# A graph network kernel on one core: norms with a root and a reciprocal of their own, and a search's step compare as a sign on ScalarE

## The chip, the core and the metric

The kernel runs on one core of a Trainium2 chip. The metric is the device time of one execution in microseconds. Below, PE is TensorE with its matmuls and transposes, DVE is VectorE, ACT is ScalarE, POOL is GpSimd, and SP is the engine whose queue issues most DMAs.

## What is computed

Two graph layers over 50,000 nodes of 128 features and 12,500 edges, sorted by destination:

```python
# layer 0: edge attributes summed by destination, an MLP with two layer norms, residual, layer norm
agg = segment_sum(edge_attr, dst)                      # destinations without edges get 0
h = layer_norm(relu(concat([x, agg, u]) @ W1 + b1)) * g1 + be1
h = layer_norm(relu(h @ W2 + b2)) * g2 + be2
x = layernorm(x + h @ W3 + b3)
# layer 1: two SAGE convolutions, rows scaled to length 1, relu; residual, layer norm
def sage_conv(x, W_l, b_l, W_r):
    mean = segment_sum(x[src], dst) / max(count, 1)
    out = mean @ W_l.T + b_l + x @ W_r.T
    return out / max(norm(out), 1e-12)
h = relu(sage_conv(x, W_l0, b_l0, W_r0))
h = relu(sage_conv(h, W_l1, b_l1, W_r1))
x = layernorm(x + h)
```

## The kernel before

Nodes are worked in groups of 512 (128 partitions by J = 4 rows each), 98 of them, the last a short one. The first stage runs 123 groups through a pipeline written as rounds: round i does, on each engine, a piece of work for groups i, i-1, ... i-9 in an order that is written out by hand in the function `body` of that engine. A group is a node group or an edge group. While edges are about, each third group is an edge group (groups 2, 5, ... 74, 25 of them), in which the rows at the edges' destinations are worked once more with their sums; from group 75 on all are node groups. The engines meet by semaphores alone. Where the pattern repeats, six rounds form the body of a loop (`run_phase`); the first and the last rounds are written out.

What a round does for its groups, with the lines of the kernel before:

- ACT: root of the three row variances of groups i-3, i-5, i-6 (L694, 12 columns) and, in the same step, of the sage norms of group i-9 (L698, 4 columns), signalled together by `std_done`; copy of the turned x (L704); relu of the first product (L709); four relus scaled by the reciprocal norm, which make `h1` of group i-9 (L715); relu of z2 (L721, only until round 84); copy of r2 (L726); copy of the turned x1 (L731); four squares with row sums of group i-8 (L738), the sage norms squared.
- DVE: row statistics of z2 (L755); the maximum of squared norm and epsilon (L789, `var`, columns 12 to 15); one reciprocal over 16 columns (L792, `inv_done`); z2 for group i-3 (L799); row statistics of y1; relu of z2 from round 84 on (L809); v3 (L816); row statistics of v3; then, where edges are about, the running sum of edge attributes (L832), the step compare of group i-2 (L838), two comparisons of group i-3 (L842, L843) and a copy of ranks (L847).
- POOL: waits for `inv_done`, then x1 = (v3 - mean) * inverse (L900, L903) and x plus bias (L908); it also gathers rows for edge groups.
- PE: products and transposes; L661 turns z2 after DVE's statistics of y1 (`ln1_raw`), L626 turns x after ACT's copy of x1 (`x1T_done`).

The search by source finds, for each edge's source, the last edge whose destination is that source. The sorted destinations are cut into blocks of 128. `steps` holds, for each block (partition) and source (column), whether the source is at or past the block's first destination; a matmul of `steps` with the differences of neighbouring blocks (`block_high`, `block_low`) leaves in bank 7 the block that the source falls in; DVE compares it (`beside`), and small matmuls with `rank_by` add up the ranks.

The buffers xT, r1T, z2 and h1 lie in one large buffer and appear in the profile as `results`. The second stage and its instructions are as they were in both kernels.

Of the kernel before, what the change touches and what calls it, by code (L numbers as in the profile page):

```python
# [20 lines left out]
ALU = mybir.AluOpType  # L21
# [91 lines left out]
def build(nc, A, out):  # L113
# [19 lines left out]
    with ExitStack() as ctx:  # L133
        def sb(name, shape, dt=F32):
            return ctx.enter_context(nc.sbuf_tensor(name, shape, dt))
# [69 lines left out]
        pivot = sb("pivot", [P, 1])  # L205
# [85 lines left out]
        with nc.Block() as block:  # L291
            @block.sync
            def _(sp):
# [31 lines left out]
                sp.dma_start(block_prev[1:BLOCKS, :], A["dst"][0:many].rearrange(by_group, n=P)).then_inc(groups_in, 16)  # L325
                many = E // P * P
# [15 lines left out]
            def _(pool):  # L342
# [4 lines left out]
                nc.gpsimd.memset(block_now, (1 << 16) - 1)  # L347
                nc.gpsimd.memset(block_prev, (1 << 16) - 1)
# [14 lines left out]
                nc.gpsimd.memset(rank_by[:, 0, 0:1], float(P)).then_inc(consts, 1)  # L363
# [33 lines left out]
            def _(dve):  # L397
# [40 lines left out]
                dve.wait_ge(groups_in, 16 * 8)  # L438
# [6 lines left out]
                V.memset(pivot[0:1, :], 0.0)  # L445
# [37 lines left out]
        ends_ready, ends_done = sem("ends_ready"), sem("ends_done")  # L483
        x1_out = [sem(f"x1_out{s}") for s in range(3)]
# [28 lines left out]
        with nc.Block() as block:  # L513
# [171 lines left out]
            def _(act):  # L685
# [3 lines left out]
                def body(at):  # L689
                    if at.i >= 3:  # L690
                        for raw, behind in ((ln1_raw, 3), (ln2_raw, 5), (ln3_raw, 6)):
                            if S.kind(at.i - behind) is not None:
                                at.wait(act, raw, lambda i: i - behind + 1)
                        ins = nc.scalar.activation(std[:, at.i % 2, 0:12].rearrange("p (l j) -> p l j", l=3), ln_part(1 - at.i % 2, 2),  # L694
                                                   ACT.Sqrt, scale=1.0 / F, bias=eps[:, :])
# [14 lines left out]
                    n = at.i - 9  # L710
                    if S.kind(n) in NODES:
                        at.wait(act, inv_done, rounds)
                        at.wait(act, h1_out[n % 2], lambda i: stored1(i - 11, 2, NODES))
                        for j in range(J):
                            ins = nc.scalar.activation(h1[:, n % 2, j, :], bank[5 + n % 2][:, j * F:(j + 1) * F], ACT.Relu,  # L715
                                                       scale=inv[:, at.i % 2, 12 + j:13 + j])
                        ins.then_inc(h1_done, 1)
# [5 lines left out]
                    if S.kind(n) is not None:  # L723
                        at.wait(act, z2_turned, lambda i: i - 3)
                        at.wait(act, y3_ready, lambda i: i - 5)
                        nc.scalar.copy(r2[:, n % 2, :], bank[3][:, :]).then_inc(r2T_done, 1)  # L726
                    n = at.i - 7
# [15 lines left out]
            def _(dve):  # L743
# [14 lines left out]
                def body(at):  # L758
# [28 lines left out]
                    if S.kind(at.i - 9) in NODES:  # L787
                        at.wait(dve, ssq_done, lambda i: J * S.upto(i - 9, *NODES))
                        V.tensor_scalar(var[:, par, 12:16], ssq[:, (at.i - 9) % 2, :], NORM_EPS * NORM_EPS, None, ALU.max).then_inc(var_done, 1)  # L789
                    if at.i >= 3:  # L790
                        at.wait(dve, std_done, rounds)
                        V.reciprocal(inv[:, par, :], std[:, par, :]).then_inc(inv_done, 1)  # L792
                        at.wait(dve, inv_done, rounds)
                    n = at.i - 3
                    if S.kind(n) is not None:
# [5 lines left out]
                        ins.then_inc(z2_done, 1)  # L801
                    n = at.i - 2
# [8 lines left out]
                    if S.kind(n) is not None:  # L811
# [8 lines left out]
                        row_stats(at, 2, v3[:, n % 2], ln3_raw)  # L820
                    if S.kind(at.i) == "edge":
# [12 lines left out]
                    if S.kind(at.i - 2) == "edge":  # L834
                        e = ((at.i - 2) % 6) // 3
                        at.wait(dve, src_row_in[e], lambda i: 16 * ((S.upto(i - 2, "edge") + 1) // 2))
                        at.wait(dve, ranked, lambda i: S.upto(i - 2, "edge") - 1)
# [10 lines left out]
                    if at.i == RANKED:  # L848
# [4 lines left out]
                        link(V.tensor_scalar(edge_no[:, :, :], ranks[:, :, :, 0], float(-P - 1), None, ALU.add))  # L853
# [390 lines left out]
```

## Time and profile before

| | us |
|---|---|
| median of 3 runs | 1354.57 (1354.14 to 1356.06) |
| profiled execution | 1354.79 |
| its span | 1352.9 |
| first stage ends, about | 805 |
| PE busy in the span | 1138.0 (84%) |
| DVE busy | 1022.5 (76%) |
| ACT busy | 1007.7 (74%) |
| POOL busy | 835.1 (62%) |

Busy shares are means over stages that differ. The first stage has two kinds of rounds, with edges about (to round 83) and without (from 84); in a view by stretches they are to be read apart. Views used below: busy time by stretch, waits (who waited for whom), and timelines of one engine, in which a row gives start, duration, engine, line and shapes, and in brackets the idle time ahead of it.

### The profile page before, as it was taken

Reading aid. Unit: us, or ns where it says so; the run is one execution under the profiler, and the core shown is the slowest. Engines: PE = TensorE matmul, PEld = TensorE weight load, DVE = VectorE, ACT = ScalarE, POOL = GpSimd, SP = SyncE. Lnnn points to the kernel's source line nnn. Section 1 sums busy time; section 2 is a strip of 40 time slices with the busy share of each in tenths; the row PEclk is TensorE's granted clock in tenths of the full one; section 3 lists DMA queues with packets and bytes.
Section 4 is the critical chain, followed back from the end, with each engine's and each line's share of the span. In section 5 each row is a group of like instructions: output and inputs, shape, how many; then the busy total and the mean of one; then the engine's idle time right before and its main releaser. Section 6 shows DMA issues by size and latency. Waiting matters only on the chain. (4 is left out here: it accounts for less than half of the span.)

```text
span 1352.9 us, 34493 instructions
## 1 busy us (share of the span) xinstructions
PE 1138.0 (84%) x8250; PEld 945.9 (70%) x8275; DVE 1022.5 (76%) x3105; ACT 1007.7 (74%) x4051; POOL 835.1 (62%) x847
## 2 busy tenths in 40 slices
PE   1599999999999998999999949999887878899900
PEld 1378777787777877888888847888755555588700
DVE  3599999999999998899989945788655555599800
ACT  0256677766767667888888867998899999998810
POOL 1467777777777775666666647766257770017775
PEclk9999999999999999999999988999999999999955
DMA  2434444444444433444444338888899998787510
GB/s 71 157 110 145 131 147 147 132 143 134 142 147 132 149 114 125 133 141 140 143 148 145 113 117 250 275 274 271 255 295 296 299 293 260 244 286 247 166 46 30
DMA packets 139120, 236.51 MB, mean 175 GB/s; under 512 B 20138, under 2 KB 34957, under 8 KB 138920
## 3 DMA queue, kind: packets, MB, share of 16 engines
q1 hardware_dynamic: 126248, 210.84, 47.6%
q0 software_dynamic: 12800, 24.85, 6.9%
q8 instruction: 28, 0.46, 0.2%
q14 instruction: 44, 0.36, 0.1%
HBM read 140.39 MB, written 96.54 MB: 175 GB/s over the span
## 5 line engine op out<-in xcount | busy, mean ns | idle before, releaser
L900 POOL TENSOR_TENSOR x<-v,ln_raw 128x512 f32<-128x512 f32 x123 | 128.8, 1047 | 168.9 <-DVE inv L792 160.5
L1095 ACT ACTIVATE junk<-bank 128x128 f32<-128x128 f32 x592 | 194.1, 540 | 0.0
L1107 ACT ACTIVATE x<-bank,nmean,inv 128x128 f32<-128x128 f32 x392 | 187.7, 876 | 0.0
L1061 PE MATMUL bank<-wbuf,x1T 128*128 128x128 f32 x1184 | 182.3, 276 | 0.0
L1216 POOL DMA_INDIRECT out_dram<-results,out_idx x100 | 99.9, 999 | 122.9 <-DMA out_dram<-x 92.7
L1061 PEld LDWEIGHTS bank<-wbuf,x1T 128*128 128x128 f32 x1184 | 170.0, 194 | 7.4
L1095 ACT ACTIVATION_READ_ACCUMULATOR junk<-bank 128x1 f32 x592 | 173.8, 471 | 0.0
L704 ACT COPY results<-bank 128x512 f32<-128x512 f32 x123 | 72.2, 587 | 122.6 <-PE bank L626 122.6
L908 POOL TENSOR_TENSOR xb<-xg,bias 128x512 f32<-128x512 f32 x123 | 157.8, 1283 | 6.8 <-PE bank L626 6.7
L903 POOL TENSOR_TENSOR x<-x,inv 128x512 f32<-128x512 f32 x123 | 136.3, 1108 | 18.6 <-POOL x L900 16.0
L1088 ACT COPY x1T<-bank 128x512 f32<-128x512 f32 x148 | 123.4, 834 | 30.0 <-PE bank L1026 29.4
L799 DVE SCALAR_TENSOR_TENSOR results<-bank,inv,bias 128x128 f32<-128x128 f32 x492 | 138.6, 344 | 5.7
L602 PE MATMUL bank<-results,wbuf 128*128 128x512 f32 x246 | 130.4, 612 | 10.1 <-DVE aggT L832 7.2
L1204 POOL DMA_INDIRECT results<-h_table,row_idx x100 | 99.7, 997 | 61.9 <-DMA h_table<-results 31.8
L816 DVE SCALAR_TENSOR_TENSOR v<-bank,inv,xb 128x128 f32<-128x128 f32 x492 | 137.1, 341 | 1.0 <-PE bank L633 0.9
L633 PE MATMUL bank<-wbuf,r 128*128 128x128 f32 x984 | 130.2, 275 | 2.1 <-DVE v L816 1.6
L593 PE MATMUL bank<-wbuf,results 128*128 128x128 f32 x984 | 130.8, 276 | 0.0
L1071 PE MATMUL bank<-xg,identity 128*128 128x512 f32 x246 | 126.0, 594 | 2.4 <-DVE bank L1133 2.4
L878 POOL DMA_INDIRECT xg<-in_x_dram,idx_now x100 | 102.7, 1027 | 40.5 <-POOL idx_now L888 21.5
L1181 POOL DMA_INDIRECT ea<-x_table,idx_now x100 | 100.1, 1001 | 44.2 <-issue 22.6
L1026 PEld LDWEIGHTS bank<-identity,rows 128*128 128x128 f32 x592 | 74.0, 143 | 73.8 <-issue 62.2
L633 PEld LDWEIGHTS bank<-wbuf,r 128*128 128x128 f32 x984 | 119.5, 192 | 2.5 <-issue 1.8
(180 smaller groups left out, 3138.3 us busy)
## 6 DMA issues: line engine op xcount, KB each, us to landing
x_table<-x SPq DMA_DIRECT2D x122, 256.0 KB, 2.0
h_table<-results SPq DMA_DIRECT2D x122, 256.0 KB
rows<-h_table SPq DMA_DIRECT2D x122, 256.0 KB
xg<-x_table SPq DMA_DIRECT2D x122, 256.0 KB, 3.7
xg<-in_x_dram SPq DMA_DIRECT2D x97, 256.0 KB, 2.7
out_dram<-x SPq DMA_DIRECT2D x97, 256.0 KB
inv_count<-inv_line SPq DMA_DIRECT2D x27, 256.0 KB, 4.3
rows<-x_table SPq DMA_DIRECT2D x25, 256.0 KB
```

The source lines that it names most:

```text
L593: mm = pe.matmul(bank[2][:, j * F:(j + 1) * F], r1T[:, n % 3, j * F:(j + 1) * F], w2c, start=True, stop=True)
L602: mm = pe.matmul(bank[1][:, :], w1x, xT[:, n % 2, :], start=True, stop=not edge)
L633: mm = pe.matmul(bank[4][:, j * F:(j + 1) * F], r2[:, n % 2, j * F:(j + 1) * F], w3c, start=True, stop=True)
L799: ins = V.scalar_tensor_tensor(out=z2[:, n % 2, j, :], in0=bank[2][:, j * F:(j + 1) * F], scalar=inv[:, par, j:j + 1], in1=bias2[:, :], op ...
L816: ins = V.scalar_tensor_tensor(out=v3[:, n % 2, j, :], in0=bank[4][:, j * F:(j + 1) * F], scalar=inv[:, par, 4 + j:5 + j], in1=xb[:, n % 3 ...
L900: Q.tensor_tensor(x1[:, n % 3], v3[:, n % 2], on_rows(ln_part(1 - at.i % 2, 1)[:, 2]), ALU.subtract).then_inc(x1_centred, 1)
L903: Q.tensor_tensor(x1[:, n % 3], x1[:, n % 3], on_rows(inv[:, at.i % 2, 8:12]), ALU.mult).then_inc(x1_done, 1)
L908: Q.tensor_tensor(xb[:, n % 3], xg[:, n % 6], bias3[:, :, :], ALU.add).then_inc(xb_done, 1)
L1061: mm = pe.matmul(zb[:, j * F:(j + 1) * F], x1T[:, n % 2, j * F:(j + 1) * F], wr, start=False, stop=j == J - 1 and k not in EDGES)
L1071: pe.matmul(bank[2 + n % 6][:, :], identity[:, :], xg[:, n % 6].rearrange("p j f -> p (j f)"), start=False, stop=True, skip_group_check=Tr ...
L1095: nc.scalar.activation(junk[:, j, :], bank[2 + n % 6][:, j * F:(j + 1) * F], ACT.Square, accum_out=ssq[:, n % 2, j:j + 1]).then_inc(ssq_re ...
L1107: ins = nc.scalar.activation(to[:, j, :], bank[2 + n % 6][:, j * F:(j + 1) * F], ACT.Identity, bias=nmean[:, at.i % 2, j:j + 1], scale=inv ...
```

## The change

1. The sage norms get a root (`norm_done`) and a reciprocal (`norm_inverted`) of their own. The maximum on DVE goes behind z2. The root of 4 columns on ACT goes behind the relu of the first product. The reciprocal of 4 columns on DVE goes behind the row statistics of v3. The scaled relus that make h1 on ACT go behind the copy of r2, and wait for that reciprocal. The first root and reciprocal have 12 columns.
2. `steps` is made on ACT as the sign of source plus `below`, where `below` is 0.5 minus the block's first destination, so it is 1 or -1 in place of 1 or 0. It stands at the head of the round, behind the root of 12. The block differences are halved, the half of the padding value is added back in the two comparisons, which thereby become scalar_tensor_tensor, and weights and offsets of the rank sum change to match. One row more is loaded into `block_prev` at the start, and two halvings and one 128x1 operation are added to the set-up.

The core of the diff:

```diff
@@ scalar engine, first stage
-                        ins = nc.scalar.activation(std[:, at.i % 2, 0:12]..., ln_part(1 - at.i % 2, 2),
-                                                   ACT.Sqrt, scale=1.0 / F, bias=eps[:, :])
-                        if S.kind(at.i - 9) in NODES:
-                            at.wait(act, var_done, lambda i: nodes(i - 9))
-                            ins = nc.scalar.activation(std[:, at.i % 2, 12:16], var[:, at.i % 2, 12:16], ACT.Sqrt)
-                        ins.then_inc(std_done, 1)
+                        nc.scalar.activation(std[:, at.i % 2, 0:12]..., ln_part(1 - at.i % 2, 2),
+                                             ACT.Sqrt, scale=1.0 / F, bias=eps[:, :]).then_inc(std_done, 1)
+                    n = at.i - 2
+                    if S.kind(n) == "edge":
+                        e = (n % 6) // 3
+                        at.wait(act, src_row_in[e], lambda i: 16 * ((S.upto(i - 2, "edge") + 1) // 2))
+                        at.wait(act, ranked, lambda i: S.upto(i - 2, "edge") - 1)
+                        nc.scalar.activation(steps[:, :], src_row[:, e, :], ACT.Sign, bias=below[:, :]).then_inc(steps_done, 1)
...
-                    n = at.i - 9
-                    if S.kind(n) in NODES:
-                        at.wait(act, inv_done, rounds)
-                        at.wait(act, h1_out[n % 2], lambda i: stored1(i - 11, 2, NODES))
-                        for j in range(J):
-                            ins = nc.scalar.activation(h1[:, n % 2, j, :], ...)
-                        ins.then_inc(h1_done, 1)
+                    if S.kind(at.i - 9) in NODES:
+                        at.wait(act, var_done, lambda i: nodes(i - 9))
+                        nc.scalar.activation(std[:, at.i % 2, 12:16], var[:, at.i % 2, 12:16], ACT.Sqrt).then_inc(norm_done, 1)
...
                         nc.scalar.copy(r2[:, n % 2, :], bank[3][:, :]).then_inc(r2T_done, 1)
+                    n = at.i - 9
+                    if S.kind(n) in NODES:
+                        at.wait(act, norm_inverted, lambda i: nodes(i - 9))
+                        at.wait(act, h1_out[n % 2], lambda i: stored1(i - 11, 2, NODES))
+                        for j in range(J):
+                            ins = nc.scalar.activation(h1[:, n % 2, j, :], ...)
+                        ins.then_inc(h1_done, 1)
@@ vector engine, first stage
+                    if at.i >= 3:
+                        at.wait(dve, std_done, rounds)
+                        V.reciprocal(inv[:, par, 0:12], std[:, par, 0:12]).then_inc(inv_done, 1)
+                        at.wait(dve, inv_done, rounds)
...
                     if S.kind(at.i - 9) in NODES:
                         at.wait(dve, ssq_done, lambda i: J * S.upto(i - 9, *NODES))
                         V.tensor_scalar(var[:, par, 12:16], ...).then_inc(var_done, 1)
-                    if at.i >= 3:
-                        at.wait(dve, std_done, rounds)
-                        V.reciprocal(inv[:, par, :], std[:, par, :]).then_inc(inv_done, 1)
-                        at.wait(dve, inv_done, rounds)
...
                         row_stats(at, 2, v3[:, n % 2], ln3_raw)
+                    if S.kind(at.i - 9) in NODES:
+                        at.wait(dve, norm_done, lambda i: S.upto(i - 9, *NODES))
+                        V.reciprocal(inv[:, par, 12:16], std[:, par, 12:16]).then_inc(norm_inverted, 1)
...
-                    if S.kind(at.i - 2) == "edge":
-                        ...
-                        V.tensor_scalar(steps[:, :], src_row[:, e, :], pivot[:, 0:1], None, ALU.is_ge).then_inc(steps_done, 1)
...
-                        V.tensor_tensor(beside[:, 0, :], bank[7][:, :], src_row[:, e, :], ALU.is_le)
-                        V.tensor_tensor(beside[:, 1, :], bank[7][:, :], src_row[:, e, :], ALU.is_equal).then_inc(compared, 1)
+                        V.scalar_tensor_tensor(out=beside[:, 0, :], in0=bank[7][:, :], scalar=HALF_PAD, in1=src_row[:, e, :],
+                                               op0=ALU.add, op1=ALU.is_le)
+                        V.scalar_tensor_tensor(out=beside[:, 1, :], in0=bank[7][:, :], scalar=HALF_PAD, in1=src_row[:, e, :],
+                                               op0=ALU.add, op1=ALU.is_equal).then_inc(compared, 1)
```

The order of ACT's instructions in a round with nodes alone, before, from the scaled relus of h1 (L715) to the next round's relu of y1 (L709); L738 are the squares, L694 and L698 the two roots (REGISTER_ALU rows compute the value of a wait in the loop):

```order
L715 ACTIVATE results<-bank,inv 128x128 x4
L726 COPY r<-bank 128x512
L73 REGISTER_ALU
L731 COPY x1T<-bank 128x512
L73 REGISTER_ALU
L738 ACTIVATE junk,ssq<-bank 128x128 x4
L694 ACTIVATE std<-ln_raw,eps 128x12
L698 ACTIVATE std<-var 128x4
L73 REGISTER_ALU
L704 COPY results<-bank 128x512
L709 ACTIVATE results<-bank,b_col 128x512
```

The same place after the change, where L702 and L723 are the roots, L715 and L720 the copy of x and the relu of y1, L732 the copy of r2, L738 the scaled relus of h1, L745 the copy of x1 and L752 the squares:

```order
L738 ACTIVATE results<-bank,inv 128x128 x4
L73 REGISTER_ALU
L745 COPY x1T<-bank 128x512
L73 REGISTER_ALU
L752 ACTIVATE junk,ssq<-bank 128x128 x4
L702 ACTIVATE std<-ln_raw,eps 128x12
L73 REGISTER_ALU
L715 COPY results<-bank 128x512
L720 ACTIVATE results<-bank,b_col 128x512
L723 ACTIVATE std<-var 128x4
L732 COPY r<-bank 128x512
L738 ACTIVATE results<-bank,inv 128x128 x4
```

h1 now stands behind the copy of r2 and directly ahead of the copy of x1 and the squares, and the root of 4 columns stands inside the round.

DVE in a round with nodes alone, before, from the maximum (L789) to the next maximum; L755 are row statistics, of y1, v3 and z2 in turn:

```order
L789 TENSOR_SCALAR var<-ssq 128x4
L792 RECIPROCAL inv<-std 128x16
L799 SCALAR_TENSOR_TENSOR results<-bank,inv,bias 128x128 x4
L73 REGISTER_ALU
L755 BN_STATS ln_raw<-bank 128x6 x2
L809 TENSOR_SCALAR results<-results 128x512
L816 SCALAR_TENSOR_TENSOR v<-bank,inv,xb 128x128 x4
L755 BN_STATS ln_raw<-v 128x6 x2
L755 BN_STATS ln_raw<-results 128x6 x2
```

After the change, with L803 and L837 the two reciprocals, L810 z2, L815 the maximum, L823 the relu of z2, L830 v3 and L769 the statistics:

```order
L803 RECIPROCAL inv<-std 128x12
L810 SCALAR_TENSOR_TENSOR results<-bank,inv,bias 128x128 x4
L815 TENSOR_SCALAR var<-ssq 128x4
L769 BN_STATS ln_raw<-bank 128x6 x2
L823 TENSOR_SCALAR results<-results 128x512
L830 SCALAR_TENSOR_TENSOR v<-bank,inv,xb 128x128 x4
L769 BN_STATS ln_raw<-v 128x6 x2
L837 RECIPROCAL inv<-std 128x4
L769 BN_STATS ln_raw<-results 128x6 x2
```

The maximum moved from ahead of the reciprocal to behind z2, and a second reciprocal stands behind the statistics of v3. ACT has two table loads in the whole program before and two after.

## Rows read from the trace of the kernel before

**Rows 1.** Busy time by stretch; busy us (instructions) of each engine, clock, DMA share, GB/s.
```profile
600.00:700.00 100.00, 100.00 (x782) 89.69 (x781) 90.84 (x310) 85.53 (x325) 63.86 (x54) 1.00 0.44 145
```
**Rows 2.** Waits, 100 to 500 us: total us, times, longest.
```profile
PE bank L661 <- DVE ln_raw L755: 21.8, 22, 1.1
DVE inv L792 <- ACT std L698: 11.4, 42, 0.3
```
**Rows 3.** Timeline of DVE, an edge period: start us, duration us, line, operation.
```profile
320.43 0.77 DVE L755 BATCH_NORM_STATS2 ln_raw<-v 128x6 f32<-128x256 f32 x2
...
323.06 0.25 DVE L792 RECIPROCAL inv<-std 128x16 f32<-128x16 f32 x1 [0.27 <-ACT std L698]
...
326.20 0.77 DVE L755 BATCH_NORM_STATS2 ln_raw<-v 128x6 f32<-128x256 f32 x2
326.89 1.03 DVE L838 TENSOR_SCALAR steps<-src_row,pivot 128x512 bf16<-128x512 int32 x1
...
328.52 0.23 DVE L792 RECIPROCAL inv<-std 128x16 f32<-128x16 f32 x1
...
331.63 0.77 DVE L755 BATCH_NORM_STATS2 ln_raw<-v 128x6 f32<-128x256 f32 x2
332.44 1.28 DVE L832 TENSOR_TENSOR_SCAN aggT<-same,aggT,bank 128x512 f32<-128x512 f32 x1
...
335.91 0.25 DVE L792 RECIPROCAL inv<-std 128x16 f32<-128x16 f32 x1 [0.27 <-ACT std L698]
```
**Rows 4.** Timeline of ACT in the same period.
```profile
321.31 0.28 ACT L738 ACTIVATE junk<-bank 128x128 f32<-128x128 f32 x1
...
324.52 1.15 ACT L715 ACTIVATE results<-bank,inv 128x128 f32<-128x128 f32 x4
325.52 0.66 ACT L721 ACTIVATE results<-results 128x512 f32<-128x512 f32 x1
...
326.51 0.64 ACT L731 COPY x1T<-bank 128x512 f32<-128x512 f32 x1
327.09 0.31 ACT L694 ACTIVATE std<-ln_raw,eps 128x12 f32<-128x12 f32 x1
```
**Rows 5.** Timelines of DVE, rounds with nodes alone.
```profile
563.27 0.41 DVE L809 TENSOR_SCALAR results<-results 128x512 f32<-128x512 f32 x1
...
748.79 0.25 DVE L792 RECIPROCAL inv<-std 128x16 f32<-128x16 f32 x1 [0.27 <-ACT std L698]
...
750.79 0.41 DVE L809 TENSOR_SCALAR results<-results 128x512 f32<-128x512 f32 x1
...
752.28 0.77 DVE L755 BATCH_NORM_STATS2 ln_raw<-v 128x6 f32<-128x256 f32 x2
...
754.30 0.25 DVE L792 RECIPROCAL inv<-std 128x16 f32<-128x16 f32 x1 [0.27 <-ACT std L698]
...
756.30 0.78 DVE L809 TENSOR_SCALAR results<-results 128x512 f32<-128x512 f32 x1
```
**Rows 6.** Timeline of ACT, a round with nodes alone.
```profile
746.68 0.59 ACT L731 COPY x1T<-bank 128x512 f32<-128x512 f32 x1
747.16 0.29 ACT L738 ACTIVATE junk<-bank 128x128 f32<-128x128 f32 x1
...
748.17 0.35 ACT L694 ACTIVATE std<-ln_raw,eps 128x12 f32<-128x12 f32 x1
```
**Rows 7.** Timelines of POOL, rounds with nodes alone.
```profile
563.34 1.24 POOL L903 TENSOR_TENSOR x<-x,inv 128x512 f32<-128x512 f32 x1 [0.18 <-POOL x L900]
...
750.80 1.30 POOL L903 TENSOR_TENSOR x<-x,inv 128x512 f32<-128x512 f32 x1 [0.18 <-POOL x L900]
...
755.75 1.04 POOL L903 TENSOR_TENSOR x<-x,inv 128x512 f32<-128x512 f32 x1
```
**Rows 8.** Timeline of DVE, second stage.
```profile
861.89 0.17 DVE L1121 TENSOR_SCALAR var<-ssq 128x4 f32<-128x4 f32 x1 [0.71 <-ACT junk L1095]
861.97 0.69 DVE L1133 SCALAR_TENSOR_TENSOR bank<-bank,inv 128x512 f32<-128x512 f32 x1
```

More of the change, by code:

```diff
@@ L204, in build @@
         block_high, block_low = [sb(c, [P, P], BF16) for c in ("block_high", "block_low")]
-        pivot = sb("pivot", [P, 1])
+        pivot, below = sb("pivot", [P, 1]), sb("below", [P, 1])
+        PAD = (1 << 16) - 1
+        HALF_PAD = PAD / 2
         steps = sb("steps", [P, G], BF16)
@@ L325, in _ @@
                 sp.dma_start(block_prev[1:BLOCKS, :], A["dst"][0:many].rearrange(by_group, n=P)).then_inc(groups_in, 16)
+                sp.dma_start(block_prev[BLOCKS:BLOCKS + 1, 0:BTAIL], A["dst"][many:E].rearrange(one_row, a=1)).then_inc(groups_in, 16)
                 many = E // P * P
@@ L346, in _ @@
                 nc.gpsimd.memset(prev_g, -2)
-                nc.gpsimd.memset(block_now, (1 << 16) - 1)
-                nc.gpsimd.memset(block_prev, (1 << 16) - 1)
+                nc.gpsimd.memset(block_now, PAD)
+                nc.gpsimd.memset(block_prev, PAD)
                 nc.gpsimd.memset(next_l, -1).then_inc(prep_p, 1)
@@ L362, in _ @@
                 pool.wait_ge(prep_p, 4)
-                nc.gpsimd.memset(rank_by[:, 0, 0:1], float(P)).then_inc(consts, 1)
+                nc.gpsimd.memset(rank_by[:, 0, 0:1], P / 2).then_inc(consts, 1)
                 nc.gpsimd.memset(rank_by[:, 1, 0:1], 1.0).then_inc(consts, 1)
@@ L435, in _ @@
                     link(V.tensor_tensor(bias3[:, j, :], bank[3][:, F:2 * F], brow[:, 1, :], ALU.add))
[L438 removed]
+                dve.wait_ge(groups_in, 16 * 9)
                 V.tensor_tensor(same_g, dst_g, prev_g, ALU.is_equal).then_inc(same_ready, 1)
@@ L444, in _ @@
                     link(V.tensor_tensor(to[:, :], block_cut, block_cut2, ALU.subtract))
-                V.memset(pivot[0:1, :], 0.0)
+                    V.tensor_scalar(to[:, :], to[:, :], 0.5, None, ALU.mult)
+                link(V.memset(pivot[0:1, :], 0.0))
+                V.tensor_scalar(below[:, :], pivot[:, :], -1.0, 0.5, ALU.mult, ALU.add)
                 dve.wait_ge(dst_in, 16 * 6)
@@ L483, in build @@
         ends_ready, ends_done = sem("ends_ready"), sem("ends_done")
+        norm_done, norm_inverted = sem("norm_done"), sem("norm_inverted")
         x1_out = [sem(f"x1_out{s}") for s in range(3)]
@@ L726, in body @@
                         nc.scalar.copy(r2[:, n % 2, :], bank[3][:, :]).then_inc(r2T_done, 1)
+                    n = at.i - 9
[3 more added lines that the diff above has]
+                        for j in range(J):
+                            ins = nc.scalar.activation(h1[:, n % 2, j, :], bank[5 + n % 2][:, j * F:(j + 1) * F], ACT.Relu,
+                                                       scale=inv[:, at.i % 2, 12 + j:13 + j])
+                        ins.then_inc(h1_done, 1)
                     n = at.i - 7
@@ L801, in body @@
                         ins.then_inc(z2_done, 1)
+                    if S.kind(at.i - 9) in NODES:
+                        at.wait(dve, ssq_done, lambda i: J * S.upto(i - 9, *NODES))
+                        V.tensor_scalar(var[:, par, 12:16], ssq[:, (at.i - 9) % 2, :], NORM_EPS * NORM_EPS, None, ALU.max).then_inc(var_done, 1)
                     n = at.i - 2
@@ L833, in body @@
                                              0.0 if at.i < 3 else aggT[:, 1 - e, G - 1:G], ALU.mult, ALU.add).then_inc(agg_done, 1)
-                    if S.kind(at.i - 2) == "edge":
-                        e = ((at.i - 2) % 6) // 3
-                        at.wait(dve, src_row_in[e], lambda i: 16 * ((S.upto(i - 2, "edge") + 1) // 2))
-                        at.wait(dve, ranked, lambda i: S.upto(i - 2, "edge") - 1)
-                        V.tensor_scalar(steps[:, :], src_row[:, e, :], pivot[:, 0:1], None, ALU.is_ge).then_inc(steps_done, 1)
                     if S.kind(at.i - 3) == "edge":
@@ L851, in body @@
                         link(V.tensor_scalar(fsel[:, 0], ranks[:, :, :, 1], 0.0, None, ALU.is_gt))
-                        link(V.tensor_scalar(edge_no[:, :, :], ranks[:, :, :, 0], float(-P - 1), None, ALU.add))
+                        link(V.tensor_scalar(edge_no[:, :, :], ranks[:, :, :, 0], float(P * P // 2 - P - 1), None, ALU.add))
                         for k, bits in enumerate((P - 1, G - P, -G)):
```

8 lines of the change are left out of this document (2 added, 6 removed).

## The prediction

> **What bounds the kernel now.** I first read the busy shares by stretch: where the first stage has nodes alone, TensorE (PE) is busy all the time, VectorE (DVE) 91%, ScalarE (ACT) 86%, with the clock granted in full [rows 1]. The second stage is touched by no line of the diff, so only the first stage (up to about 805 us) is counted. Then the waits between 100 and 500 us, where edges are about, a stretch of 64 rounds or some 21 periods of three rounds: PE waits 21.8 us for DVE's row statistics, about 1.0 a period, and DVE waits 11.4 us for ACT's root, 0.27 in each of 42 rounds [rows 2]. PE's own work thus fills all but a few per cent there too, and ACT seems to have room. But a share of busy time says nothing about order: ACT and DVE hand small results to each other in every round, so I read their timelines, first a period with an edge group [rows 3, 4], then a round with nodes alone [rows 5, 6].
>
> I name a round i by i mod 3. Edge groups enter in rounds ≡2. A node's norms are treated nine rounds after it enters, so in rounds ≡0 and ≡1 while edges are about, and in every round from 84 on.
>
> **What the change removes.** (a) The step compare on DVE (L838): 1.03 [rows 3], one for each of the 25 edge groups. (b) DVE's wait for the second root: squares, maximum, root of 4, reciprocal of 16 stood in one line, 0.27 a round [rows 2]. (c) The comparison against block starts becomes a scalar_tensor_tensor of the same 128x512; I cost it at nothing, since one of that form takes 0.69 [rows 8], and it stands in a part of the period where DVE isn't the last by this change's own reckoning (below, round ≡2 to ≡0); at 0.05 more each it would be 2 us in all, which the range takes in.
>
> **What it adds.** The Sign on ACT is 128x512 from SBUF. The nearest ACT row is the relu of z2, as large and from SBUF, 0.66 [rows 4]; I take that, between 0.48 (the copy of x1 until its follower starts, [rows 6]) and 1.03 (the DVE form, [rows 3]). It stands ahead of the copy of x, for which ACT waits for PE anyway, and neither of its ends is on the loop below. So it costs nothing on the path; if that cover were gone it would be 0.66 x 25 = 16 us.
>
> The order of instructions is what matters. Now ACT does in a round: root of 12, (Sign), copy of x, relu of y1, root of 4, (relu of z2), copy of r2, **then the four scaled relus that make h1**, copy of x1, four squares; the next round begins with the root of 12. And DVE does: statistics of z2, reciprocal of 12, z2, maximum, statistics of y1, (relu), v3, statistics of v3, **then the reciprocal of 4** that h1 waits for. Queued behind the waiting h1 on ACT are the copy of x1, the squares and the next round's root of 12; DVE waits for that root before it can make the next z2. Before, h1 waited for a reciprocal at the head of DVE's round and had its 1 us done while DVE was at work. Now two stretches that ran side by side follow each other: DVE from the reciprocal of 12 to the reciprocal of 4, then ACT from h1 to the root of 12.
>
> **Rounds with nodes alone.** Before, reciprocal to reciprocal is 748.79 to 754.30 = 5.51 [rows 5]. After, the loop is
> - DVE: reciprocal to the statistics of v3, 748.79 to 752.28 = 3.49; the maximum put between, 0.08 (start to start 861.89 to 861.97, [rows 8]; its own 0.17 is the upper bound); the statistics themselves hold DVE 0.69 (326.20 to 326.89, [rows 3]); reciprocal of 4 and the hand-over 0.22 (an estimate between the 0.17 of the maximum of 4 [rows 8] and the 0.25 of the reciprocal of 16 [rows 5], with 0.04 behind it). 4.48.
> - ACT: h1 1.00 (324.52 to 325.52, [rows 4]); copy of x1 0.48 (746.68 to 747.16), squares 1.01 (747.16 to 748.17), root of 12 0.35, hand-over 0.04 [rows 6]. 2.88.
>
> Together 7.36, which is 1.85 more. PE has 5.5 of work at most in such a round and can't be the bound at 7.36. The relu of z2 moved to DVE marks these rounds: there are 42 (84 to 125), so **42 x 1.85 = 77.7 us**.
>
> **Periods with an edge.** Into round ≡1: before, statistics of v3 at 320.43, reciprocal at 323.06, 2.63 [rows 3]. After, h1 can begin when the copy of r2 lets it, at 321.31 [rows 4], which PE sets; the reciprocal of 4 would be ready at 320.43 + 0.69 + 0.22 = 321.34, earlier still by what DVE gained before. Then h1 1.00, squares 1.01, root 0.35, hand-over 0.04: 323.71. +0.65. In round ≡1 the maximum: +0.08. Into round ≡2: before 326.20 to 328.52 = 2.32. After 0.69 + 0.22 + 1.00 + 0.58 (copy of x1 to root, 326.51 to 327.09, [rows 4]) + 0.31 + 0.04 = 2.84. +0.52, less the 0.12 for which the scan stood idle behind the statistics (331.63 + 0.69 to 332.44, [rows 3]). Here the compare is gone, and its room is filled by the wait: what was to be the gain is hidden. Into round ≡0: no h1 stands in round ≡2, so DVE is free of the maximum and root and could be 0.4 earlier (335.91, [rows 3]); but PE's work from the scan on to its transpose, which sets the copy of r2, is as long as before, so that gives nothing. Sum +1.13 a period. The first h1 is in round 9, node rounds start at 84: 25 periods, **25 x 1.13 = 28.3 us**.
>
> **A lock between DVE and GpSimd (POOL).** In the rounds with nodes alone DVE's relu (L809, SBUF to SBUF) starts at 750.79 and takes 0.41 while POOL's multiply (L903) starts at 750.80 and takes 1.30 [rows 5, 7]. Six rounds from the end of that part the relu starts 0.55 behind the multiply: it takes 0.78 and ends at 757.08, 0.29 after the multiply's end at 756.79 (755.75 + 1.04); the multiply takes its plain 1.04 [rows 5, 7]. So who comes first works and the other stands still. Now the maximum goes ahead of the relu and shifts it 0.08, while the multiply hangs on the reciprocal as before. The lead was 0.01 here and 0.07 at 563.27 [rows 5, 7]. Where POOL gets ahead, the relu ends 0.29 after a multiply that runs from +2.01 to +3.05, at +3.34 rather than at +2.00 + 0.08 + 0.41 = +2.49: 0.85 a round. I count it for 18 of the 36 rounds that run as a loop (the last six have the multiply ahead already, and it ends before it matters): **15.3 us**. None of them is the lower bound, all 36 the upper, 30.6.
> The Trainium skill, "SBUF — State Buffer", section "Who interferes with whom", has this as its rule: whichever of the two engines issues first gets the shared pair of ports for the whole instruction and the other fully blocks; by that rule the trace agrees, and a shift of a few hundredths is enough to turn the order round.
>
> **Ends.** The fill (rounds 4 and 7) loses two compares, at most 2 us, I take -1. The six last rounds, with less on DVE, lengthen by between nothing and 1.85 each; I take +3.
> Sum 77.7 + 28.3 + 15.3 + 2 = 123.3 on the profiled execution's 1354.8, which is also the median of the runs within 0.3: **1478 us**, slower.
>
> **Rivals.**
> 1. All 36 rounds lose the lock: 1478 + 15 = 1493. Speaks for it: the lead is 0.01 where the shift is 0.08. Against: where the lead is 0.07 the relu may keep it. Chance 0.16.
> 2. Only the node rounds lengthen; in the edge periods removed work and new wait cancel (the compare's 1.03 and the 0.27 waits are paid back somewhere that I take as PE's): 1478 - 28 = 1450. Chance 0.14.
> 3. Faster. The mechanism: ACT comes to h1's place later than the reciprocal of 4, and has h1, squares and root done before DVE wants the root; then DVE's relief is real and PE loses its 1.0 a period of waiting [rows 2], 25 us, while node rounds stay PE's: 1330. It decides when the copy of r2 starts over a microsecond later than DVE's statistics of v3, with 2.5 us of DVE work still ahead of the reciprocal. In the rows the reciprocal follows 2.63 and 2.32 after those statistics, and ACT alone needs 2.4 and 1.9 from h1 on. Chance 0.04, and 0.02 that gains and losses cancel within 0.2%.
> 4. The clock: with 5.5 of work in 7.4 us PE idles a quarter of each round, and if the granted clock fell to 1.2 GHz PE's node rounds would go to some 10 us, over 1550. The trace has 1.00 granted in this stage [rows 1]. Chance 0.03.
> 5. The Sign doesn't share a table with the root, and each change of function costs a load. The compiled order has two loads before and two after, so no. Chance 0.01.
> The Trainium skill, "ScalarE: Activation LUTs", section "What ACT_TABLE_LOAD costs", puts a switch to another set at 2.66 us; 50 switches would be 133 us by that figure, and none is in this case's order.
>
> **Numbers.** Forecast as above, with the lock in none to two thirds of the rounds: chance 0.60, own range 1460 to 1490. The bounds: none of the lock and rival 2 give about 1435, all of it with 0.4 more a period 1503. 8 in 10 lie from 1450 to 1502. A measurement of this kernel can tell 0.2% from no change: faster by more 0.04, within 0.02, slower 0.94.
>
> **What would show it.** Right: waits of DVE's reciprocal of 12 for ACT's root of 12 of over 2 us in node rounds and over 1 us in rounds ≡1 and ≡2; waits of ACT's h1 for DVE's reciprocal of 4; reciprocal to reciprocal 7.4 (or 8.2 with the lock) in node rounds and periods near 19.9; relu durations near 1.3 where the lock was lost; PE at 75% between 550 and 800 us. Wrong: node rounds at 5.5, or the first stage ending near 800 us.

## The result, and the profile after

| | before | after |
|---|---|---|
| median of the runs, us | 1355.32 | 1512.44 (1511.32 to 1513.6) |
| ratio | 1 | 1.1157 (1.1138 to 1.1177) |
| span of the profiled execution | 1352.9 | 1510.5 |
| reciprocal to reciprocal in node rounds, mean of rounds 84 to 125 | 5.53 | 8.16 |
| period of three rounds with edges, mean of rounds 9 to 84 | 18.49 | 20.12 |
| last reciprocal of the first stage starts at | 804.43 | 959.53 |

Slower, by more than forecast: 157 us rather than 123. The time lies 22 us beyond the prediction's own range (1460 to 1490) and 10 us beyond the wider one, in which it put 8 of 10 chances (1450 to 1502). Of the 157.6 us that the span grew by, 155.1 lie in the first stage.

The busy time by stretch in the kernel after (stretch, its length, then busy us and instructions of PE, weight loads, DVE, ACT, POOL, then clock, DMA share, GB/s), against [rows 1]:

```profile
300.00:400.00 100.00, 86.36 (x651) 71.91 (x655) 83.05 (x260) 67.38 (x218) 69.23 (x69) 1.00 0.41 127
...
700.00:800.00 100.00, 72.20 (x523) 60.09 (x523) 71.12 (x221) 56.70 (x217) 42.25 (x37) 1.00 0.29 97
```

No engine is near full any more in the node rounds, PE at 72% where it was at 100. Busy shares that fall together, with no engine and no DMA at its limit (DMA share 0.29), are what a ring of waits would leave; the next view names it. The clock stayed granted in full (1.00 in both stretches).

The waits from 650 to 850 us, some 24 node rounds of the kernel after (total, times, longest). L803 is the reciprocal of 12, L702 the root of 12, L738 are the relus of h1, L837 the reciprocal of 4, L723 the root of 4, L815 the maximum:

```profile
DVE inv L803 <- ACT std L702: 55.7, 24, 2.4
ACT results L738 <- DVE inv L837: 35.0, 25, 1.4
...
PE bank L669 <- DVE ln_raw L769: 30.0, 24, 1.3
PE bank L634 <- ACT x1T L745: 25.6, 24, 1.1
ACT std L723 <- DVE var L815: 21.1, 24, 1.0
```

DVE waits for ACT 2.3 us a round and ACT for DVE 1.4: the ring that the prediction described. Before, the first of these was 0.27 [rows 2] and the second wasn't there.

One such round on DVE in the kernel after (start, duration, line, operation, and in brackets the idle time ahead), for [rows 5]:

```profile
761.65 0.23 DVE L803 RECIPROCAL inv<-std 128x12 f32<-128x12 f32 x1 [2.28 <-ACT std L702]
...
762.96 0.58 DVE L815 TENSOR_SCALAR var<-ssq 128x4 f32<-128x4 f32 x1
763.45 0.75 DVE L769 BATCH_NORM_STATS2 ln_raw<-bank 128x6 f32<-128x256 f32 x2
...
764.12 0.89 DVE L823 TENSOR_SCALAR results<-results 128x512 f32<-128x512 f32 x1
...
764.93 1.11 DVE L830 SCALAR_TENSOR_TENSOR v<-bank,inv,xb 128x128 f32<-128x128 f32 x4
766.08 0.76 DVE L769 BATCH_NORM_STATS2 ln_raw<-v 128x6 f32<-128x256 f32 x2
766.76 0.16 DVE L837 RECIPROCAL inv<-std 128x4 f32<-128x4 f32 x1
...
769.93 0.23 DVE L803 RECIPROCAL inv<-std 128x12 f32<-128x12 f32 x1 [2.36 <-ACT std L702]
```

The same round on ACT, for [rows 6]:

```profile
767.03 1.14 ACT L738 ACTIVATE results<-bank,inv 128x128 f32<-128x128 f32 x4 [1.43 <-DVE inv L837]
768.05 0.60 ACT L745 COPY x1T<-bank 128x512 f32<-128x512 f32 x1
768.51 0.32 ACT L752 ACTIVATE junk<-bank 128x128 f32<-128x128 f32 x1
...
769.53 0.37 ACT L702 ACTIVATE std<-ln_raw,eps 128x12 f32<-128x12 f32 x1
```

And on POOL, for [rows 7]:

```profile
762.47 1.05 POOL L914 TENSOR_TENSOR x<-v,ln_raw 128x512 f32<-128x512 f32 x1 [4.53 <-DVE inv L803]
763.69 1.04 POOL L917 TENSOR_TENSOR x<-x,inv 128x512 f32<-128x512 f32 x1 [0.18 <-POOL x L914]
```

Two things are to be seen. The ring: reciprocal of 12, reciprocal of 4 at 766.76, h1 at 767.03, root of 12 at 769.53, reciprocal of 12 at 769.93. ACT's part, from h1 on, is 2.90, against 2.88 forecast. And the lock, twice over: the maximum of 128x4 begins at 762.96 and ends at 763.54, just when POOL's subtraction ends (762.47 + 1.05 = 763.52). It holds DVE for 0.49 and not 0.08. This pushes the relu to 764.12, far behind POOL's multiplication (763.69), for whose end at 764.73 it waits: 0.89 long and not 0.41. Both are the lock that the prediction describes for the relu alone.

An edge period on DVE in the kernel after, for [rows 3]; L849 is the scan:

```profile
340.45 0.77 DVE L769 BATCH_NORM_STATS2 ln_raw<-v 128x6 f32<-128x256 f32 x2
...
343.82 0.23 DVE L803 RECIPROCAL inv<-std 128x12 f32<-128x12 f32 x1 [1.80 <-ACT std L702]
...
345.12 0.52 DVE L815 TENSOR_SCALAR var<-ssq 128x4 f32<-128x4 f32 x1
345.56 0.75 DVE L769 BATCH_NORM_STATS2 ln_raw<-bank 128x6 f32<-128x256 f32 x2
...
347.37 0.77 DVE L769 BATCH_NORM_STATS2 ln_raw<-v 128x6 f32<-128x256 f32 x2
...
350.10 0.23 DVE L803 RECIPROCAL inv<-std 128x12 f32<-128x12 f32 x1 [1.25 <-ACT std L702]
...
354.03 1.28 DVE L849 TENSOR_TENSOR_SCAN aggT<-same,aggT,bank 128x512 f32<-128x512 f32 x1
...
357.08 0.21 DVE L803 RECIPROCAL inv<-std 128x12 f32<-128x12 f32 x1
...
358.47 0.66 DVE L815 TENSOR_SCALAR var<-ssq 128x4 f32<-128x4 f32 x1
359.05 0.75 DVE L769 BATCH_NORM_STATS2 ln_raw<-bank 128x6 f32<-128x256 f32 x2
```

Piece by piece against before: statistics of v3 to reciprocal, into round ≡1, 3.37 (2.63); on to the next statistics of v3 3.55 (3.14); into round ≡2 2.73 (2.32); on to the scan 3.93 (3.92); scan to reciprocal 3.05 (3.47). The two turns with an h1 cost 0.74 and 0.41. The maximum costs 0.44 and 0.58, start to start, where it meets POOL's subtraction, here too. The 0.42 by which the scan is sooner followed by the reciprocal is the gain that the prediction had seen and counted as hidden: in the sixth piece, from that reciprocal to the statistics of v3 that close the period, 0.54 go again (357.08 to 360.85 after, 335.91 to 339.14 before).

### The profile page after: what moved, and what is told of

It reads as the page before. It is cut to its first block and busy times, and to the rows that moved or that the text cites. A ratio compares the mean times of both kernels' runs of the same rounds, so it can differ in the third digit from the quotient of the medians.

```text
span 1510.5 us, 34667 instructions
## 1 busy us (share of the span) xinstructions
PE 1166.8 (77%) x8250; PEld 951.4 (63%) x8275; DVE 1043.5 (69%) x3181; ACT 1022.2 (68%) x4076; POOL 833.7 (55%) x847
## 5 line engine op out<-in xcount | busy, mean ns | idle before, releaser
L922 POOL TENSOR_TENSOR xb<-xg,bias 128x512 f32<-128x512 f32 x123 | 164.4, 1337 | 7.5 <-PE bank L634 7.4
L1230 POOL DMA_INDIRECT out_dram<-results,out_idx x100 | 99.6, 996 | 123.3 <-DMA out_dram<-x 93.1
L738 ACT ACTIVATE results<-bank,inv 128x128 f32<-128x128 f32 x392 | 112.1, 369 | 76.3 <-DVE inv L837 75.8
L803 DVE RECIPROCAL inv<-std 128x12 f32<-128x12 f32 x129 | 28.9, 224 | 189.6 <-ACT std L702 189.6
L669 PE MATMUL bank<-identity,results 128*128 128x128 f32 x492 | 77.1, 279 | 106.6 <-ACT results L727 53.4
L732 ACT COPY r<-bank 128x512 f32<-128x512 f32 x123 | 72.1, 586 | 124.0 <-PE bank L669 123.9
L1102 ACT COPY x1T<-bank 128x512 f32<-128x512 f32 x148 | 123.3, 833 | 31.9 <-PE bank L1040 30.8
L810 DVE SCALAR_TENSOR_TENSOR results<-bank,inv,bias 128x128 f32<-128x128 f32 x492 | 138.5, 344 | 5.8
L715 ACT COPY results<-bank 128x512 f32<-128x512 f32 x123 | 75.5, 613 | 97.7 <-PE bank L634 97.7
L917 POOL TENSOR_TENSOR x<-x,inv 128x512 f32<-128x512 f32 x123 | 128.2, 1043 | 18.6 <-POOL x L914 16.1
L830 DVE SCALAR_TENSOR_TENSOR v<-bank,inv,xb 128x128 f32<-128x128 f32 x492 | 136.5, 337 | 1.7 <-PE bank L641 1.5
L669 PEld LDWEIGHTS bank<-identity,results 128*128 128x128 f32 x492 | 54.1, 141 | 122.6 <-issue 60.7
```

The lines of the kernel that those rows point to most:

```text
L669: mm = pe.transpose(bank[3][:, j * F:(j + 1) * F], z2[:, n % 2, j, :], identity[:, :])
L810: ins = V.scalar_tensor_tensor(out=z2[:, n % 2, j, :], in0=bank[2][:, j * F:(j + 1) * F], scalar=inv[:, par, j:j + 1], in1=bias2[:, :], op ...
L830: ins = V.scalar_tensor_tensor(out=v3[:, n % 2, j, :], in0=bank[4][:, j * F:(j + 1) * F], scalar=inv[:, par, 4 + j:5 + j], in1=xb[:, n % 3 ...
L922: Q.tensor_tensor(xb[:, n % 3], xg[:, n % 6], bias3[:, :, :], ALU.add).then_inc(xb_done, 1)
L1230: Q.indirect_dma_start(out=out, out_offset=bass.IndirectOffsetOnAxis(ap=out_idx[:, g, j:j + 1], axis=0), in_=results[:, g, j, :], in_offse ...
```

## The experiments

The theory on test is the **order theory**: the loss comes from a ring of two hand-overs in each round, DVE's reciprocal of 4 to ACT's h1, and ACT's root of 12, queued behind h1, copy and squares, to DVE's reciprocal of 12. Its rivals: the Sign's load on ACT; a VectorE that is slower by itself; and beside both the **lock theory** for what the forecast missed. The edits are given in short form.

### e1 and e2: each half of the change alone

```diff
 e1, against the kernel after: the norms part undone
-  root 12; [Sign]; copy x; relu y1; root 4; relu z2; copy r2; h1; copy x1; squares
+  root 12; root 4; [Sign]; copy x; relu y1; h1; relu z2; copy r2; copy x1; squares
 e2, against the kernel after: the Sign part undone
-  nc.scalar.activation(steps[:, :], src_row[:, e, :], ACT.Sign, bias=below[:, :])
+  V.tensor_scalar(steps[:, :], src_row[:, e, :], pivot[:, 0:1], None, ALU.is_ge)
```

> The change with its norms part undone: maximum, roots of 12 and 4 and one reciprocal of 16 in a line as before, h1 behind the relu of y1; the Sign on ScalarE, the comparisons and weights as changed. Order theory (the second hand-over between VectorE and ScalarE, with h1 ahead of the squares and the next root, makes the whole loss): this is the kernel before but for 25 compares that lay beside TensorE's work, so 1345 to 1358 us. Rival (the Sign on ScalarE, 0.77 us ahead of the copy of x, does a good part of the loss): over 1390 us.

> The change with its Sign part undone (compare on VectorE, plain comparisons, old weights). Order theory: the compare on VectorE lies inside the wait for ScalarE's root, so 1505 to 1518 us, within 7 us of the changed kernel. Rival (the Sign does part): under 1480 us.

e1: 1356.93 us, ratio 1.0007 (0.9997 to 1.0017), and the same periods as before (18.49 and 5.53). e2: 1513.14 us, ratio 1.1157 (1.1135 to 1.1179). The norms part makes the whole loss, and the Sign part makes no difference in either setting: 25 instructions taken off the engine that is busy over 90% of the time, and nothing gained. The reason differs with the setting. In the old order the compare stood ahead of a scan for which DVE has to wait for PE as soon as it comes earlier. Without the compare (e1) the turn into round ≡2 takes 1.35 and not 2.32, but the scan then comes 4.90 behind the reciprocal and not 4.02 (medians), and waits 0.49 to 0.71 for PE's transpose of the edge attributes (L679) in nearly every period:

```profile
332.83 1.28 DVE L846 TENSOR_TENSOR_SCAN aggT<-same,aggT,bank 128x512 f32<-128x512 f32 x1 [0.60 <-PE bank L679]
```

In the changed order the compare lies inside DVE's wait for the root: in e2 that wait is 0.85 where it is 1.25 in the kernel after, and the turn is 2.74 long in both.

### e3: h1 behind the squares

```diff
-  copy r2; h1; copy x1; squares; (next round) root 12
+  copy r2; copy x1; squares; h1; (next round) root 12
```

> The changed kernel with the four scaled relus of h1 moved behind the squares on ScalarE, nothing else. Order theory: the copy of x1 (0.47) and the squares (1.01) leave the loop; node rounds go from 8.24 to about 6.7 us, 42 of them 63 us less, edge periods lose 0.45 (only the copy of x1, since in the other round the copy of r2 and the squares come ahead in either order), 11 us less: about 1437 us. If the loop were VectorE's alone (locks, longer instructions), the place of h1 would not matter: 1505 to 1515 us.

1450.62 us, ratio 1.0704 (1.0679 to 1.0729). Node rounds took 6.69, edge periods 20.02. Timeline of e3, both engines:

```profile
707.41 0.16 DVE L837 RECIPROCAL inv<-std 128x4 f32<-128x4 f32 x1
...
707.68 1.14 ACT L751 ACTIVATE results<-bank,inv 128x128 f32<-128x128 f32 x4
...
708.70 0.32 ACT L702 ACTIVATE std<-ln_raw,eps 128x12 f32<-128x12 f32 x1
...
709.06 0.23 DVE L803 RECIPROCAL inv<-std 128x12 f32<-128x12 f32 x1 [0.83 <-ACT std L702]
```

The squares were done while DVE was at v3 and its statistics, and 1.47 us a node round went, the length of copy and squares. So the place of h1 in ACT's queue makes this part of the loss, and not work on either engine. In the edge periods I expected 0.45 less and only 0.1 came. They are of two kinds: of the 16 from round 24 to 72, nine took 19.7 to 19.9, against 20.2 to 20.6 in the kernel after, and seven took 21.3 to 21.5, in which DVE waits for PE's products ahead of v3 and of the scan. Why PE comes late in these seven stays open.

### e4: the maximum back at its old place

```diff
+  V.tensor_scalar(var[:, par, 12:16], ssq[...], NORM_EPS * NORM_EPS, None, ALU.max)
   V.reciprocal(inv[:, par, 0:12], std[:, par, 0:12])
   z2
-  V.tensor_scalar(var[:, par, 12:16], ssq[...], NORM_EPS * NORM_EPS, None, ALU.max)
```

> The changed kernel with the maximum of squared norm and epsilon put back ahead of the reciprocal of 12, where GpSimd is idle; the two roots and two reciprocals stay apart. Lock theory (the small maximum stands still until GpSimd's subtraction ends, 0.49 start to start rather than 0.08, and pushes the relu behind GpSimd's multiplication): node rounds in the loop fall by 0.8 to 0.9 us, relu back to 0.41, 36 of them 31 us; edge periods fall by 0.4 to 0.9, 10 to 22 us; about 1465 us. Without a lock, a 128x4 operation is worth 0.08 us wherever it stands: 1505 to 1512 us.

1462.34 us, ratio 1.078 (1.075 to 1.0811). Node rounds 7.32, edge periods 19.62. Timeline of e4, where the relu is 0.41 again and now begins at POOL's very start:

```profile
708.07 0.17 DVE L803 TENSOR_SCALAR var<-ssq 128x4 f32<-128x4 f32 x1 [2.16 <-ACT junk L752]
708.26 0.23 DVE L806 RECIPROCAL inv<-std 128x12 f32<-128x12 f32 x1
...
710.24 0.41 DVE L823 TENSOR_SCALAR results<-results 128x512 f32<-128x512 f32 x1
710.24 1.30 POOL L917 TENSOR_TENSOR x<-x,inv 128x512 f32<-128x512 f32 x1 [0.18 <-POOL x L914]
```

50 us for a 128x4 operation put elsewhere. This kernel is also one in which the forecast's order terms can be read without these two locks: 7.32 - 5.53 = 1.79 a node round (forecast 1.85), 19.62 - 18.49 = 1.13 a period (forecast 1.13). But it also takes the maximum's own 0.08 out of DVE's part, which the forecast counts; e6, below, leaves it there and gives 1.80 and 1.27.

### e5: a small operation put into the kernel before

```diff
   z2
+  if S.kind(at.i - 9) in NODES:
+      V.tensor_scalar(spare4[:, :], spare4b[:, :], 1.0, None, ALU.max)
   statistics of y1
```

> The kernel before with one operation more: a maximum of a 128x4 buffer into another one, read and written by nobody else, on VectorE between z2 and the statistics of y1, in each round that treats norms (the place that the change gives the maximum). Lock theory: it stands still until GpSimd's subtraction ends, 0.4 to 0.5 us start to start, and in node rounds the relu behind it falls behind GpSimd's multiplication and takes 0.8 to 0.9; node rounds 5.53 to 6.2 or 6.4, 25 to 30 us for the 36 in the loop, and 8 to 20 us for the 25 periods: 1388 to 1405 us. Without a lock it is an operation of 0.08 us, mostly in front of waits: 1355 to 1362 us.

1396.76 us, ratio 1.03 (1.0283 to 1.0316); node rounds 6.14, edge periods 19.16. Timelines of e5, POOL and DVE, once with edges and once with nodes alone:

```profile
309.10 1.04 POOL L904 TENSOR_TENSOR x<-v,ln_raw 128x512 f32<-128x512 f32 x1 [1.18 <-DVE inv L794]
309.58 0.58 DVE L805 TENSOR_SCALAR spare<-spare4b 128x4 f32<-128x4 f32 x1
...
662.28 1.05 POOL L904 TENSOR_TENSOR x<-v,ln_raw 128x512 f32<-128x512 f32 x1 [2.54 <-DVE inv L794]
662.77 0.58 DVE L805 TENSOR_SCALAR spare<-spare4b 128x4 f32<-128x4 f32 x1
...
663.51 1.04 POOL L907 TENSOR_TENSOR x<-x,inv 128x512 f32<-128x512 f32 x1 [0.18 <-POOL x L904]
663.94 0.89 DVE L813 TENSOR_SCALAR results<-results 128x512 f32<-128x512 f32 x1
```

98 operations on 4 elements a partition, which depend on nothing and on which nothing depends, cost 41 us: 0.42 each on the mean, though only 72 of them took over 0.5 (36 in edge periods, 36 in the node rounds of the loop). Both of their ends, 310.16 and 663.35, come 0.02 after POOL's (310.14 and 663.33).

### e6: POOL later

```diff
   at.wait(pool, inv_done, rounds)
+  if S.kind(at.i - 5) is not None:
+      at.wait(pool, v3_done, lambda i: i - 4)
```

> The changed kernel with GpSimd's subtraction and multiplication held until VectorE's v3 of the same round is there, so that neither lies beside the maximum or the relu; VectorE's and ScalarE's order unchanged. Lock theory: maximum 0.08 start to start, relu 0.41, node rounds 8.2 to about 7.4 (the reciprocal of 4 may meet GpSimd instead, 0.1 to 0.4), edge periods 20.1 to about 19.6: 1465 to 1480 us. If the longer maximum and relu had their reason on VectorE itself: 1505 to 1515 us, with the same durations.

1468.76 us, ratio 1.084 (1.0824 to 1.0856); node rounds 7.33, edge periods 19.76. DVE's timeline in e6, with the order of the change untouched:

```profile
706.82 0.23 DVE L803 RECIPROCAL inv<-std 128x12 f32<-128x12 f32 x1 [2.26 <-ACT std L702]
...
708.12 0.16 DVE L815 TENSOR_SCALAR var<-ssq 128x4 f32<-128x4 f32 x1
708.19 0.76 DVE L769 BATCH_NORM_STATS2 ln_raw<-bank 128x6 f32<-128x256 f32 x2
708.87 0.41 DVE L823 TENSOR_SCALAR results<-results 128x512 f32<-128x512 f32 x1
```

A wait added to POOL makes the kernel 44 us faster than the changed one, since maximum (0.07 start to start) and relu (0.41) are alone. Together with e4 and e5 this shows the lock from three sides: move the victim, add a victim, move the holder.

### e7: the reciprocal of 4 earlier

```diff
   statistics of y1
+  V.reciprocal(inv[:, par, 12:16], std[:, par, 12:16]).then_inc(norm_inverted, 1)
   relu; v3; statistics of v3
-  V.reciprocal(inv[:, par, 12:16], std[:, par, 12:16]).then_inc(norm_inverted, 1)
```

> The changed kernel with VectorE's reciprocal of 4 directly behind the statistics of y1, ahead of relu, v3 and its statistics. Order theory: h1 then starts behind the copy of r2, 1.5 us earlier in node rounds; the loop goes from the reciprocal of 12 over the statistics of y1, TensorE's transpose, the copy of r2, h1, copy of x1, squares and root: 6.7 us a node round rather than 8.2, 62 us less, and the relu's lock drops out of it; edge periods change by less than 0.3: about 1447 us. If h1 did not wait for this reciprocal, no change: 1505 to 1515 us.

1444.09 us, ratio 1.0658 (1.0642 to 1.0674); node rounds 6.68, edge periods 20.01. The other side of the ring: with DVE's hand-over early, the ring runs through PE's transpose and the copy of r2, behind which h1 starts without a wait for DVE:

```profile
706.07 0.58 ACT L732 COPY r<-bank 128x512 f32<-128x512 f32 x1 [1.24 <-PE bank L669]
...
706.55 1.15 ACT L738 ACTIVATE results<-bank,inv 128x128 f32<-128x128 f32 x4
```

Both e3 and e7 shorten the ring at one place, and each leaves 6.7.

### e8 to e10: a version without the ring

In e8 h1 is made one round later, behind the next round's root of 12, where ACT used to wait for the turned x; the maximum is ahead of the reciprocal of 12.

```diff
   root 12 (of this round)
+  n = at.i - 10
+  if S.kind(n) in NODES:
+      at.wait(act, norm_inverted, lambda i: nodes(i - 10))
+      at.wait(act, h1_out[n % 2], lambda i: stored1(i - 12, 2, NODES))
+      h1[:, n % 2, j, :] = relu(bank[5 + n % 2] * inv[:, 1 - at.i % 2, 12 + j])   (four)
   [Sign]; copy x; relu y1; root 4; relu z2; copy r2
-  h1 of group at.i - 9
   copy x1; squares
```

> A version that might beat both: roots and reciprocals apart and the Sign on ScalarE as in the change, the maximum ahead of the reciprocal of 12, and the four scaled relus of h1 one round later, behind the next round's root of 12, so that they fill ScalarE's wait for the turned x and wait for nothing. Order theory: no hand-over is left between h1 and VectorE's next reciprocal; node rounds are TensorE's again, 5.4 to 5.5; edge periods lose the second root from the path and a little before the scan, 18.1 to 18.4: 1335 to 1352 us, against 1355 of before. Rival (ScalarE's other work in the round, or the split itself, holds the rounds): over 1360 us.

1353.25 us, ratio 0.9988 (0.9978 to 0.9998), just above the range expected. Edge periods fell to 18.10 and node rounds to 5.49, 11 us ahead of the kernel before at round 125; but the last reciprocal began at 802.43, only 2 ahead. The waits of e8 in its last six rounds (771 to 803 us) name what took it back, PE's product of x1 (L647) behind h1 (L709) of the same round:

```profile
PE bank L647 <- ACT results L709: 13.8, 6, 3.0
```

In e9 the rounds from 126 on, which have no z2 left to make, have root, reciprocal and h1 where the kernel before has them. e10 is e9 with the compare on DVE.

> The version with h1 one round later (maximum first, Sign on ScalarE), but in the last rounds, from the one that has no z2 left to make (126), h1, its root and its reciprocal stand as in the kernel before. Order theory: in those six rounds the product of x1 on TensorE waited for h1 of the same round (1.7 to 1.9 us, 5.3 us a round) and they took 30.7 us in all against 22.1 before; with the old order there they take 22 to 24, 7 to 9 us less: 1342 to 1348 us, a ratio of 0.991 to 0.995. If the time of the last rounds had another reason, 1350 to 1356.

> The same version with the compare on VectorE as in the kernel before, in place of the Sign on ScalarE. With no hand-over in the way the compare's 0.5 to 1.0 us on VectorE lies ahead of a scan that waits 0.6 to 0.7 us for TensorE's transpose: if that slack covers it, the time is within 4 us of the version with the Sign (and the Sign part of the change is worth nothing in either setting); if not, 5 to 12 us more.

e9: 1348.33 us, ratio 0.994 (0.9927 to 0.9954). Its last six rounds took 24.5 us (22 to 24 expected), against 30.7 in e8 and 22.1 before. e10: 1347.72 us, ratio 0.9934 (0.992 to 0.9948), the same within its uncertainty. So the split of roots and reciprocals, together with h1 a round later, is worth something (0.6%) where the ring is not closed, and the Sign part makes no difference there either that these runs could tell.

## Why the prediction was wrong

| | forecast, us | measured, us |
|---|---|---|
| edge periods, rounds 9 to 84 | 28.3 | 40.8 |
| node rounds, 84 to 125, order | 77.7 | 75.2 (from e4) |
| node rounds, lock | 15.3 | 34.4 (after less e4) |
| fill and last rounds | 2 | 4.6 |
| sum | 123.3 | 155.1 |

The measured ones are differences of the reciprocals' starts between the traces. The node rows hold the 42 turns from the reciprocal of round 84 to that of round 126, as the forecast does. In the edge row 28.1 are e4's and 12.7 the lock's; read from e6 in place of e4 they are 31.8 and 9.1. Two terms failed: the price of the maximum in the edge periods (nothing beyond 0.08 forecast, 9 to 13 us measured) and the number of rounds in which the relu loses the lock (18 forecast, 36 measured, 19 us more).

- **What bounds it, and the ring**: right. The mechanism, its place in every round and its price stood as worked out: 1.79 (e4) and 1.80 (e6) measured against 1.85 a node round, 1.13 and 1.27 against 1.13 a period, once the lock is taken out. That e4 gives the 1.13 exactly is in part luck: the forecast has the maximum's 0.08 in one round of a period, e4 in none, and e6 in two.
- **The compare hidden, the Sign free, the comparisons free**: right. e1 and e2 show the pair to be worth nothing. The Sign took 0.71 to 0.78 (0.66 taken), the comparisons 0.67 and 0.68 as before.
- **A step that failed: the cost of the maximum at its new place.** I took 0.08 from a row of the second stage [rows 8], where POOL issues DMAs and makes no more than a copy of 128x4, and 0.17 as the upper bound. At its new place it lies in POOL's subtraction and stands still until that ends: 0.52 to 0.58 long in all 36 node rounds of the loop, and 0.5 to 0.7 in 37 of the 50 edge-period rounds with norms; the other 13, and the 12 after the loop, took 0.16 to 0.17. I had the lock in hand and applied it to the relu alone; the operation that I moved is of the same kind, single input, from SBUF to SBUF, and 4 columns were held as 512 were. The bound wasn't one, since it came from rows without the neighbour. In the edge periods this is 9 to 13 us that the forecast doesn't have at all.
- **The other step that failed: the relu's lock in half the rounds.** The count of 18 had no ground in the rows. The two leads that they show, 0.01 and 0.07, are both shorter than the shift of 0.08 that I took myself, and in the whole trace before the leads of these 36 rounds lie between 0.005 and 0.071. All 36 lost the lock in the kernel after (0.89 long in each). The shift there is 0.47 (764.12 - 761.65 = 2.47 behind the reciprocal, 750.79 - 748.79 = 2.00 before); no run has a shift of 0.08 alone, but by these leads it would have been enough. The price was right: rounds 84 to 119 took 8.23 and in e4 7.28, 0.95 each, against 0.85 and 0.08 forecast, and the relu ends 3.36 behind the reciprocal (forecast 3.34). So in these rounds the time for which the maximum stands still costs little of its own: it is taken from the wait of the relu, which is 0.89 long and not near 1.3, as I had it among the signs. All 36 locked was rival 1, which had 0.16; its 1493 lacked the edge periods' share.
- **The last six rounds**: 6.2 us more, of which 2.0 lie on the turn from 125 to 126, which the forecast has among its 42 node rounds; the other five turns took 4.2 more, and I took 3. The first three of the six went from 4.7, 3.9 and 3.4 to 6.7, 5.4 and 5.3, the last three only from 3.5, 3.5 and 3.0 to 3.8, 3.8 and 3.3.
- **The clock**: held at full (1.00) in node rounds with PE at 72%. Rivals 2 to 5 didn't come about.

Of the reading of waits: in the kernel after, the waits from 100 to 500 us put 44.0 us of PE's idle time to ACT's relu of z2 (L727). It isn't its releaser. PE's transpose began at 346.46, the relu ended at 346.40 and the statistics of y1 at 346.31; in node rounds, where no such relu exists, PE begins 0.15 after the same statistics (764.20 to 764.35), as here. The code asks only for the relu of the round before. Where two events end within a tenth of each other, the view takes the last.

## What to carry to other kernels

An engine with time to spare can still close a ring: before adding a hand-over between two engines, write down for one round what stands behind the waiting instruction in its queue, and whether the other engine needs that before its next hand-over. If it does, two stretches that ran side by side are added. Work that waits belongs behind the last thing that the other engine waits for, if need be one round later, where it fills a wait that is there anyway; and look at the last rounds of the pipeline apart.

The price of a small operation is that of its place. Take it from rows where the same neighbour engine is at work, not from the shortest row of its kind.

## What the hardware showed that I had not expected

A VectorE tensor_scalar of 4 elements a partition, from SBUF to SBUF, that starts while GpSimd runs a tensor_tensor on SBUF waits for its end: 0.58 long rather than 0.16, in e5 with no dependence of any kind. The Trainium skill, "SBUF — State Buffer", section "Who interferes with whom", says of VectorE's modes that use both ports that whoever issues first holds the port pair shared with GpSimd for the whole instruction, and that tensor_scalar can enter these modes when its operands meet the conditions; the trace agrees, with 562 ns as the median of 98 maxima in the kernel after and 157 as the shortest.

The compare that was taken off VectorE was such a case already: its duration ran from 0.47 to 1.38 in the kernel before. In 18 of 25 periods it started while GpSimd was at x plus bias (L908), which ended 0.75 to 0.77 later, and took 1.03 to 1.05; where L908 had ended, or ended within 0.21, it took 0.47 to 0.50.

In the kernel after, GpSimd's subtraction starts 0.76 to 0.90 after the start of VectorE's reciprocal in the node rounds that run as a loop, and 0.30 to 0.31 after it in rounds 120 to 125, which are written out, with the same waits in the program (893.29 to 893.59, 908.47 to 908.78). Who meets whom thus differs between the two kinds of rounds: in those written out the maximum took 0.16 in all six, and they took 7.59 where those in the loop took 8.23.
